# Two-layer cross attention on eight cores: high parts of wq and wo brought in by converting DMAs from GpSimd's queue

## What was changed

The float32r tiles of the high parts of wq and wo are filled by four transfers of 512 KB, issued by GpSimd straight from memory. The float32 tiles (wq_raw, wo_raw) are still loaded by SyncE, since the low part is still whole less high. ScalarE's eight copies are gone, and GpSimd's subtractions wait for two transfers instead of a copy.

```diff
     "scalar": """
-        keys0_out, ctx_hi, wq_hi 0, values0_hi, exp0 0, ... wv_hi 2, y_hi 0, y_hi 1, wo_hi 0, wq_hi 1, wo_hi 1, keys_hi 3,
-        queries_hi 0, wq_hi 2, queries_hi 1, ... wq_hi 3, ... wo_hi 2, ... wo_hi 3, ...
+        keys0_out, ctx_hi, values0_hi, exp0 0, ... wv_hi 2, y_hi 0, y_hi 1, keys_hi 3, queries_hi 0, queries_hi 1, ...
     "gpsimd": """
-        wv_lo 0, wq_lo 0, ctx_lo, wv_lo 1, wv_lo 2, wq_lo 1, wv_lo 3, norm 0, wq_lo 2, norm 1, norm 2,
+        wq_in 0, wv_lo 0, wq_in 1, wq_lo 0, ctx_lo, wv_lo 1, wv_lo 2, wq_lo 1, wo_in 0, wo_in 1, wv_lo 3,
+        norm 0, wq_lo 2, norm 1, norm 2, norm 3, wo_lo 0, norm 4, norm 5, wq_lo 3, norm 6, norm 7, wo_lo 1,
...
+            def load_wq(n):
+                pool.wait_ge((xT_in, wk_in[0])[n], 16)
+                cols = slice(n * HALF, (n + 1) * HALF)
+                pool.dma_start(wq_s[0][:, :, cols], wq.rearrange("(k p) n -> p k n", p=P)[:, :, cols])\
+                    .then_inc(wq_hi_in[n], 16)
+
+            def load_wo(n):
+                pool.wait_ge(wq_in[1], 16)
+                rows = slice(n * PAIRS // 2, (n + 1) * PAIRS // 2)
+                pool.dma_start(wo_s[0][:, rows, :], wo.rearrange("(k p) n -> p k n", p=P)[:, rows, :])\
+                    .then_inc(wo_hi_in[n], 16)
+
             def split_wq(c):
-                pool.wait_ge(wq_hi, c + 1)
+                if c % 2 == 0:
+                    pool.wait_ge(wq_in[c // 2], 16)
+                    pool.wait_ge(wq_hi_in[c // 2], 16)
...
             def split_wo(c):
-                pool.wait_ge(wo_hi, c + 1)
+                if c % 2 == 0:
+                    pool.wait_ge(wo_in[c // 2], 16)
+                    pool.wait_ge(wo_hi_in[c // 2], 16)
...
-            def split_wq(c):
-                if c % 2 == 0:
-                    act.wait_ge(wq_in[c // 2], 16)
-                cols = slice(c * D, (c + 1) * D)
-                copy(wq_s[0][:, :, cols], wq_raw[:, :, cols]).then_inc(wq_hi, 1)
...
-            def split_wo(c):
-                if c % 2 == 0:
-                    act.wait_ge(wo_in[c // 2], 16)
-                rows = slice(2 * c, 2 * c + 2)
-                copy(wo_s[0][:, rows, :], wo_raw[:, rows, :]).then_inc(wo_hi, 1)
```

More of the change, by code:

```diff
@@ L60 @@
     "scalar": """
[L61 to L72, removed]
+        keys0_out, ctx_hi, values0_hi, exp0 0, exp0 1, exp0 2, exp0 3, keys_hi 0, wv_hi 0, turn0_hi,
+        keys_hi 1, keys_hi 2, wv_hi 1, wv_hi 2, y_hi 0, y_hi 1, keys_hi 3, queries_hi 0, queries_hi 1,
+        values_tail_hi, wv_hi 3, exp 0 0, queries_hi 2, exp 0 1, exp 1 0, queries_hi 3, exp 1 1, exp 2 0,
+        values_out 0, exp 2 1, values_out 1, turned_out 0, exp 3 0, exp 3 1, values_tail_twice, exp 4 0,
+        exp 4 1, queries_hi 4, tail_hi 0, exp 5 0, exp 5 1, queries_hi 5, exp 6 0, exp 6 1, attend_hi 0,
+        exp 7 0, exp 7 1, attend_hi 1, turned_out 5, exp 8 0, exp 8 1, queries_hi 6, turned_out 6, exp 9 0,
+        exp 9 1, tail_hi 1, exp 10 0, queries_hi 7, exp 10 1, attend_hi 2, turned_out 8, exp 11 0, exp 11 1,
+        attend_hi 3, turned_out 9, exp 12 0, exp 12 1, turned_out 10, exp 13 0, exp 13 1, tail_hi 2,
+        exp 14 0, turned_out 12, exp 14 1, exp 15 0, turned_out 13, attend_hi 4, attend_hi 5,
+        tail_half_hi 0, exp 15 1, turned_out 14, attend_half_hi 6 0, attend_half_hi 7 0, tail_half_hi 1,
+        turned_out 15, attend_half_hi 6 1, attend_half_hi 7 1""",
     "vector": """
@@ L87 @@
     "gpsimd": """
-        wv_lo 0, wq_lo 0, ctx_lo, wv_lo 1, wv_lo 2, wq_lo 1, wv_lo 3, norm 0, wq_lo 2, norm 1, norm 2,
-        norm 3, wo_lo 0, norm 4, norm 5, wq_lo 3, norm 6, norm 7, wo_lo 1, norm 8, norm 9, wo_lo 2, norm 10,
-        norm 11, norm 12, norm 13, wo_lo 3, norm 14, norm 15, rstd 0, rstd 1""",
+        wq_in 0, wv_lo 0, wq_in 1, wq_lo 0, ctx_lo, wv_lo 1, wv_lo 2, wq_lo 1, wo_in 0, wo_in 1, wv_lo 3,
+        norm 0, wq_lo 2, norm 1, norm 2, norm 3, wo_lo 0, norm 4, norm 5, wq_lo 3, norm 6, norm 7, wo_lo 1,
+        norm 8, norm 9, wo_lo 2, norm 10, norm 11, norm 12, norm 13, wo_lo 3, norm 14, norm 15, rstd 0,
+        rstd 1""",
 }
@@ L246, in cross_attention @@
         y_ready, y_out, y_hi, y_lo = sem("y_ready"), sem("y_out"), sem("y_hi"), sem("y_lo")
-        wq_hi, wq_lo, wo_hi, wo_lo = sem("wq_hi"), sem("wq_lo"), sem("wo_hi"), sem("wo_lo")
+        wq_lo, wo_lo = sem("wq_lo"), sem("wo_lo")
+        wq_hi_in = [sem("wq_hi_in0"), sem("wq_hi_in1")]
+        wo_hi_in = [sem("wo_hi_in0"), sem("wo_hi_in1")]
         ctx_hi, ctx_lo, wv_hi, wv_lo = sem("ctx_hi"), sem("ctx_lo"), sem("wv_hi"), sem("wv_lo")
@@ L391, in _ @@
                     norm(*at)
+                elif kind == "wq_in":
+                    load_wq(*at)
+                elif kind == "wo_in":
+                    load_wo(*at)
                 elif kind == "wq_lo":
@@ L553, in _ @@
                     y_split(*at)
-                elif kind == "wq_hi":
-                    split_wq(*at)
                 elif kind == "ctx_hi":
@@ L559, in _ @@
                     split_wv(*at)
-                elif kind == "wo_hi":
-                    split_wo(*at)
                 elif kind == "keys_hi":
```

## The program it belongs to

```python
x = _L0_xattn_ref(x, ctx, Wq, Wk, Wv)          # softmax(q k^T / 16) v + x, one head of 256
Qh = (x @ W_Q).reshape(B, Lq, 16, 64)...       # the second layer, 16 heads
Kh, Vh = (ctx @ W_K) ..., (ctx @ W_V) ...
scores = Qh @ Kh^T / 8 + causal mask
ctx_out = softmax(scores) @ Vh
x = layernorm(x + ctx_out @ W_O) * ln_gamma + ln_beta
```

## Where the time went without the edit

| what | value |
|---|---|
| time, median of 3 runs | 101.97 us (101.52 to 102.03) |
| span of the profiled execution, slowest core | 99.4 us |
| spans of the eight cores | 96.3 to 99.4 us |
| TensorE busy | 86.2 us (87%) |
| ScalarE busy | 66.2 us (67%) |
| GpSimd busy | 48.1 us (48%) |
| DMA | 6.53 MB in one hardware queue |
| issue of the two wv halves | 1.57 us in all, from 6.82 us |
| x_cols | issued at 2.74 us, lands 7.9 us later |

### One profiled run, no edit

How to read it: one execution, slowest core, us unless ns; L and a number is a source line. 1 busy time by engine, 2 the same in 40 slices (tenths; PEclk the granted TensorE clock), 3 DMA queues, 4 the chain that set the end, 5 groups by cost and what they waited for, 6 DMA issues and landing times.

```text
span 99.4 us, 1643 instructions; the slowest of 8 cores (96.3 to 99.4 us)
## 1 busy us (share of the span) xinstructions
PE 86.2 (87%) x526; PEld 67.7 (68%) x526; DVE 59.8 (60%) x143; ACT 66.2 (67%) x213; POOL 48.1 (48%) x62
## 2 busy tenths in 40 slices
PE   5972999498769999999989999999999999999800
PEld 5952959195547977878965589855999649795800
DVE  1000013698956869659794978766777718358581
ACT  5020004899796998989899989967999788371100
POOL 5999000066950145968613994684055582503030
PEclk9999589999999999999999999999999999999998
DMA  1989899995100000000000000000000000000113
GB/s 26 225 133 337 162 242 364 385 309 187 53 0 0 3 3 0 0 0 7 0 0 0 0 0 0 0 7 3 0 3 0 0 0 0 7 0 0 49 56 106
DMA packets 5064, 6.63 MB, mean 67 GB/s; under 512 B 320, under 2 KB 3264, under 8 KB 5056
## 3 DMA queue, kind: packets, MB, share of 16 engines
q1 hardware_dynamic: 5056, 6.53, 22.9%
HBM read 6.00 MB, written 0.52 MB: 66 GB/s over the span
## 4 chain that ended last, share of the span: by engine, by line
PE 61%; DMA 13%; ACT 10%; issue 5%; DVE 4%; SPq 3%; POOLq 1%; DVEq 0%; POOL 0%
PE scores L789 14%; DMA wq_raw<-wq_dram 13%; PE acc L789 12%; PE job L789 9%; PE turned_main L936 8%; PE job L966 6%; PE job L996 2%; PE job L947 2%; PE job L949 2%; ACT pt_tail L406 2%; DVE keys_lo L637 2%; PE turned_main L789 2%; ACT keys_hi L406 2%; ACT v_tail_hi L406 1%; ACT exps L503 1%
## 5 line engine op out<-in xcount | busy, mean ns | idle before, releaser
L354 POOL TENSOR_TENSOR probs<-exps,inv_sums 128x512 f32<-128x512 f32 (+1 forms) x32 | 21.7, 702 | 20.9 <-DVE inv_sums L670 20.8
L503 ACT ACTIVATE exps<-scores,neg_max 128x154 f32<-128x154 f32 x64 | 24.2, 390 | 2.9 <-DVE neg_max L664 1.7
L664 DVE TENSOR_REDUCE neg_max<-scores 128x2 f32<-128x308 f32 x32 | 15.1, 476 | 6.8 <-PE scores L789 6.2
L360 POOL TENSOR_TENSOR cT_lo<-pt_main,cT_hi 128x512 fp32r<-128x512 f32 x4 | 5.1, 1277 | 16.6 <-ACT cT_hi L406 16.6
L503 ACT ACTIVATION_READ_ACCUMULATOR exps<-scores,neg_max 128x1 f32 x64 | 13.0, 204 | 0.0
L789 PE MATMUL scores<-keys_hi,qT_hi 128*128 128x308 f32 x32 | 11.6, 363 | 0.8 <-ACT exps L503 0.6
L789 PEld LDWEIGHTS scores<-keys_hi,qT_hi 128*128 128x128 f32 x32 | 6.1, 190 | 6.1 <-issue 3.4
L936 PE MATMUL turned_main<-ident,probs 128*128 128x128 f32 x64 | 9.8, 276 | 0.2 <-ACT pt_main L406 0.2
L789 PE MATMUL scores<-keys_lo,qT_hi 128*128 128x308 f32 x32 | 9.7, 304 | 0.0
L789 PE MATMUL scores<-keys_hi,qT_lo 128*128 128x308 f32 x32 | 9.7, 303 | 0.0
L936 PEld LDWEIGHTS turned_main<-ident,probs 128*128 128x128 f32 x64 | 7.4, 140 | 2.8 <-issue 2.0
(11 more groups left out here) (136 smaller groups left out, 214.2 us busy)
## 6 DMA issues: line engine op xcount, KB each, us to landing
pt_main<-wk_dram SPq DMA_DIRECT2D x2, 512.0 KB, 11.0
wq_raw<-wq_dram SPq DMA_DIRECT2D x2, 512.0 KB, 13.4
pt_main<-wv_dram SPq DMA_DIRECT2D x2, 512.0 KB, 12.4
wo_raw<-wo_dram SPq DMA_DIRECT2D x2, 512.0 KB, 13.5
x_cols<-xT_dram SPq DMA_DIRECT2D x1, 512.0 KB, 7.9
out_dram<-yT SPq DMA_DIRECT2D x4, 128.0 KB, 1.8
wk_s<-wk_dram SPq DMA_DIRECT2D x1, 256.0 KB, 3.2
wq_s<-wq0T_dram SPq DMA_DIRECT2D x1, 256.0 KB, 6.9
```

The costliest lines, as they stand in the source:

```text
L354: last = pool.tensor_tensor(dst, exps[:, s % RING, :, first:first + width], inv_sums[:, t, :].unsqueeze(2).broadcast_to([P, HG, width]), A ...
L360: return pool.tensor_tensor(dst, whole, hi.bitcast(F32), ALU.subtract)
L503: last = act.activation(exps[:, s % RING, h, :], bank_of("scores", s, pair)[:, a * J:(a + 1) * J], ACT.Exp, bias=neg_max[:, t, h:h + 1], a ...
L664: dve.tensor_reduce(neg_max[:, t, 2 * pair:2 * pair + 2], two, AX.X, ALU.max, negate=True)\
```

## Forecast, written ahead of the run

TensorE was taken to bound 28.5 to 93 us, with the front able to move the end; 101.97 + 0.5 (later wv) - 0.3 (ScalarE's lighter load) = 102.2 us, range 100.7 to 103.5.

## Measured

New time over old: 1.0272, so slower.

The changed kernel takes 104.59 us (median; 104.34 to 104.96) against 102.03 us for the kernel before on the same chip: ratio 1.0272, 95% interval 1.0222 to 1.0323. It is slower by 2.6 us, where 102.2 us was forecast. Some executions of every kernel here are over 1.5% longer than its fastest; the ratios, and the medians and spans in the table of experiments, leave them out.

A forecast was written before the change was run, and what follows sets the result against it.

The forecast's parts named there:

- TensorE bounds the stretch from 28.5 us on, so the end is moved by the opening: From 28.5 to 93 us TensorE is busy 63.26 of 64.50 us; only the front can shift its dense stretch.
- ScalarE, freed from wq, stands for wv next: In the front, ScalarE's work could run about 1.7 us earlier, but its first cut of wv still needs a load.
- the 0.9 us that the prediction counted as gained: In the front, without new traffic, wv's first half comes at about 19.2 us against a copy start of 20.08.
- 0.52 MB more is 1.4 us, wv lands near 20.6, and 0.5 us is lost: GpSimd's first wq transfer, at some 375 GB/s ahead of wv, delays wv's copy and the queries by half a microsecond.
- The sum, 101.97 + 0.5 - 0.3: Whole kernel: 101.97 us plus 0.5 for late wv, less 0.3 for ScalarE's lighter load, gives 102.2 us.
- The later wq and wo transfers come when there is slack: GpSimd's transfers after the first half of wq were given no cost in the sum.
- 0.3 us from ScalarE's lighter load: From 28.5 to 93 us, dropping ScalarE's rounding of wq and wo gains 0.3 of TensorE's 1.24 us idle.

## Looking back

### Why the prediction was wrong

It forecast 102.2 us (100.7 to 103.5), as 0.5 us of delay by the new transfer less 0.3 us of ScalarE's work in the dense stretch. It measured 104.59 us. The main cause of the outcome is that the stretch of queries, scores and attention starts later, 2.6 us in the mean over the cores (29.67 us against 27.08). 1.1 us of it comes because GpSimd now subtracts for wq while VectorE subtracts for y, and 1.5 us because ScalarE's copy of the first cut of wv starts later. Of this 1.5 us about 1.0 us is GpSimd's new transfer, in whose way wv's first half lands: with the whole transfer in, the copy started at 19.38 to 19.93 us in four profiled executions, without it at 18.44 and 18.92. The other 0.5 us is not assigned; x, which lands before the new transfer is issued, came 0.45 us later in this execution than in that of the kernel before (10.70 us against 10.25). On the slowest core it was 2.3 us for the copy and 1.05 us for the collision.

- **TensorE bounds the stretch from 28.5 us on, so the end is moved by the opening:** this held. From the first product of the queries to the end the two kernels take 70.68 us and 70.60 us; what happened, happened ahead of it.
- **ScalarE, freed from wq, stands for wv next:** this held on the slowest core, whose copy of wv's first cut was released by the landing of wv, and on four of eight cores in all. On the other four TensorE's first-layer work or the keys came last. With three quarters of the first transfer taken out and the collision too, the kernel took 101.12 us against 100.78 for the kernel before beside it, ratio 1.0029: nothing of the 0.9 us that the prediction counted as gained came, as five of eight cores then stood for wv.
- **0.52 MB more is 1.4 us, wv lands near 20.6, and 0.5 us is lost:** right mechanism, mis-sized term. In the mean over the cores the middle one of the three wv transfers took 13.0 us and not 11.6 to land, which is the 1.4 us. But the time is that of the slowest core: there it was 15.3 us, and the landing went from 18.89 to 22.38 us, 3.5 us later. Before, it had come 1.2 us ahead of the copy; so the copy started 2.3 us later and not 0.5. With the transfer alone added to the kernel before, the time was 1.0145 times that of before, about 1.4 us more; with the collision alone taken out of the changed kernel it was still 1.0218 times.
- **The sum, 101.97 + 0.5 - 0.3, has no term for GpSimd.** This is the step that failed: an interference of GpSimd and VectorE was put at nothing, without a reason, and it cost 1.1 us. ScalarE's second rounding of wq came after y's in its list, and so had kept GpSimd's subtraction clear of VectorE's low parts of y. Taken away, the two run at once: the pair took 2.92 us and not 1.86. With a wait that holds the subtraction back until y is done, the distance from the products of wv's tail to the queries went from 4.34 us back to 3.25 in the mean, and the kernel took 102.97 us against 100.78, ratio 1.0218; with the rounding merely moved ahead of y in the kernel before, without any new transfer, it grew from 3.24 to 4.31 us on all cores.
- **"The later wq and wo transfers come when there is slack"** held. With them in place, and only the first transfer cut and the subtraction held back, the ratio to before was 1.0029.
- **0.3 us from ScalarE's lighter load:** this did not come, 0.08 us at most, with ScalarE busy 3.1 us less there.
- The two causes do not add simply in the time of the slowest core: with either of them taken out of the changed kernel the ratio stays near 1.022, against 1.0247 with none taken out, and the intervals are 0.6 to 0.8% to each side. In the mean of the eight spans they show more evenly: 98.1 to 98.3 us in the kernel before and with both taken out, 98.8 and 99.1 us with the transfer alone, 99.5 and 99.7 us with the collision alone, 99.9 us with both. With the collision alone TensorE idles 2.0 us ahead of the queries, and on two cores (in the changed kernel with most of the first transfer gone) or four (in the kernel before with the rounding moved) its granted clock fell in them, to 0.50 on the slowest, 4.60 us for 12 products that take 3.02 us at the full clock; the slowest core was each time among them. Two and four other cores idled 2.0 us as well and kept the full clock; why is open.
- Why one core's wv lands some 3 us later while another's moves little is open too. It is not the new transfer alone: with no transfer of GpSimd's on any core, one core's first half of wv once took 15.3 us to land. In the slowest core of the changed kernel the DMA engines moved 275 GB/s from 17.5 to 20 us, where the slowest core before had 383, but no run here separates two queues on one core from what the other seven take from memory.

The Trainium skill, "SBUF — State Buffer", section "Who interferes with whom", says that a VectorE instruction with two inputs in SBUF contends with a GpSimd instruction that reads SBUF, as its second input comes through a read interface that the two share. It calls the shared ports an exclusive lock. The trace agrees: GpSimd's subtraction ran from 29.74 to 31.45 us, and VectorE's, started at 30.3, ended 1.75 us later, 0.5 us after GpSimd's; alone it takes 0.68. "DMA: Bandwidth & Descriptors" of the Trainium skill, section "Issuing engines are not separate DMA queues", says that transfers started by different engines run on the same 16 DMA engines and interleave. The runs agree here as well: wv, in SyncE's queue, lands later in the mean through a transfer of GpSimd's that was issued after it (on the slowest core at 11.67 us, wv at 7.13).

### What to carry to other kernels

Before an engine is freed from a step, ask which other engine was waiting for that step, and what it will now run against: a wait can be what keeps two engines apart. A transfer put into another engine's queue shares the DMA engines with the loads issued before it; in a phase in which they are full, price it on the slowest core's next load, not on the mean, and over several executions, as one core's landing can be 3 us late without it. And a wait that is taken off an in-order engine is worth only the distance to its next one.

### What the runs showed of the hardware

- A float32 subtraction of VectorE on 128x512 elements, both inputs in SBUF, took 0.68 us alone and 1.75 us beside a GpSimd subtraction, which itself took 1.71 us and not 1.28. The queries' low parts, of the same size but with one input from PSUM, took 0.66 to 0.69 us each of the eight times in the kernel before, four of them in part beside GpSimd's operations on SBUF.
- 512 KB sent from GpSimd, with conversion to float32r, took 0.74 to 0.95 us of GpSimd to issue. Over the eight cores of the changed kernel the two transfers of wq landed 9.2 to 11.7 us after issue, the two of wo, issued last, 4.3 to 6.9 us.
- The first half of wv, 512 KB on SyncE's queue, landed 10.5 to 13.0 us after issue over the cores in one execution without GpSimd's transfers, and 11.1 to 15.3 us in another.
